# ScalarE's group sums written to the SBUF tile directly, without a PSUM bank and a copy

### What does this kernel compute?

```python
idx_i, idx_j = np.triu_indices(32, k=1)
xi = e[:, idx_i, :]                          # e: (512, 32, 64)
xj = e[:, idx_j, :]
left = jnp.einsum('bpd,pde->bpe', xi, W)     # W: (496, 64, 64)
z = jnp.sum(left * xj, axis=-1)              # (512, 496)
h = jnp.concatenate([z, dense_ctx], axis=1)  # (512, 512)
h = jnp.maximum(h @ W_top1 + b_top1, 0.0)    # 512
h = jnp.maximum(h @ W_top2 + b_top2, 0.0)    # 256
y = h @ W_top3                               # 1
```

### What was edited?

ScalarE's `accum_out` points into `sums` instead of the PSUM bank `acc`, the copy at the end of each part is gone with its semaphore, the fold waits for ScalarE's last sum, and from the third part on ScalarE waits ahead of its first group, not ahead of the copy, for the fold that frees its buffer of `sums`. The PSUM bank stays under another name for its use at the start.

```diff
-                if part:
-                    act.wait_ge(act_summed, part)
+                if part >= 2:
+                    act.wait_ge(folded, part - 1)
                 for j, g in enumerate(g for p, g in GOES["A"] if p == part):
                     act.wait_ge(left_taken, SLOT["main", part, g] + 1)
                     for e in range(16):
                         half, i, o = e // 8, e // 2 % 4, e % 2
                         k = 64 * i + 32 * half + 2 * PLACE[g][1] + o
                         p = prod_act[:, (NACT * part + j) % ACT_BUFS, e, :]
-                        op = act.activation(p, p, ACT.Copy, accum_out=acc[:, k:k + 1])
+                        op = act.activation(p, p, ACT.Copy, accum_out=sums[:, part % 2, k:k + 1])
                     op.then_inc(act_added, 1)
-                if part >= 2:
-                    act.wait_ge(folded, part - 1)
-                act.wait_ge(act_added, NACT * (part + 1))
-                act.activation(sums[:, part % 2, :2 * P].rearrange("p (k r) -> p k r", r=32)[:, :, :2 * NACT],
-                               acc[:, :2 * P].rearrange("p (k r) -> p k r", r=32)[:, :, :2 * NACT],
-                               ACT.Copy).then_inc(act_summed, 1)
...
             def fold(part):
-                pe.wait_ge(act_summed, part + 1)
+                pe.wait_ge(act_added, NACT * (part + 1))
```

More of the change, by code:

```diff
@@ L302, in build @@
         zsum = ctx.enter_context(nc.psum_tensor("zsum", [P, BANK], F32))
-        acc = ctx.enter_context(nc.psum_tensor("acc", [P, BANK], F32))
+        spread_more = ctx.enter_context(nc.psum_tensor("spread_more", [P, BANK], F32))
         ids_loaded = sem("ids_loaded")
@@ L324, in build @@
         act_added = sem("act_added")
-        act_summed = sem("act_summed")
         dve_summed = sem("dve_summed")
@@ L340, in spread @@
         def spread(i):
-            return (zsum, acc)[i // 4][:HOT_P, PB * (i % 4):PB * (i % 4) + PB]
+            return (zsum, spread_more)[i // 4][:HOT_P, PB * (i % 4):PB * (i % 4) + PB]
         def zsums(pair):
```

### What does the profiler show before the change?

The page is one execution under the profiler, slowest core; times in us unless marked ns, Lnnn a source line. Parts: engine busy times, 40 slices in busy tenths (PEclk is TensorE's granted clock), DMA queues, the critical chain, the costliest instruction groups (busy, mean ns, idle before and its releaser), DMA issues.

```text
span 278.3 us, 6804 instructions
## 1 busy us (share of the span) xinstructions
PE 229.4 (82%) x2136; PEld 145.2 (52%) x2136; DVE 191.3 (69%) x245; ACT 180.3 (65%) x1669; POOL 143.2 (51%) x181
## 2 busy tenths in 40 slices
PE   4824979878879686998878799789979875999996
PEld 4713754545566442355456446465346643555685
DVE  4910556667668665676686666956966856799993
ACT  0000197789970748999991498897789182979970
POOL 5772145556545445555552555255657475386800
PEclk9985889999999799799799989988988995999999
DMA  6999954011011001100000001010000000000000
GB/s 196 372 364 292 324 184 133 19 24 26 17 21 19 18 19 19 27 16 20 19 19 12 19 19 27 5 27 19 20 12 19 12 21 10 4 0 3 2 2 0
DMA packets 11065, 16.54 MB, mean 59 GB/s; under 512 B 3715, under 2 KB 3718, under 8 KB 10902
## 3 DMA queue, kind: packets, MB, share of 16 engines
q1 hardware_dynamic: 7190, 12.17, 12.9%
q0 software_dynamic: 3840, 3.94, 7.0%
HBM read 16.10 MB, written 0.00 MB: 58 GB/s over the span
## 4 chain that ended last, share of the span: by engine, by line
PE 56%; DVE 21%; issue 13%; another core or an unknown queue 9%; DVEq 0%
PE left L650 18%; PE left L660 16%; PE zsum L674 8%; DVE prod_col L533 7%; DVE prod_act L511 6%; PE left L630 4%; PE left L726 3%; DVE prod_col L529 2%; PE zsum L700 2%; PE left L736 1%; DVE sums L563 1%; DVE prod_col L483 1%; DVE prod_pool L511 1%; PE left L745 1%
## 5 line engine op out<-in xcount | busy, mean ns | idle before, releaser
L457 ACT ACTIVATE prod_act<-prod_act 128x64 f32<-128x64 f32 x832 | 173.4, 339 | 50.4 <-DVE prod_act L511 38.1
L408 POOL DMA_INDIRECT rows<-tbl_dram,ids x120 | 113.3, 944 | 109.2 <-DVE prod_col L533 37.8
L457 ACT ACTIVATION_READ_ACCUMULATOR prod_act<-prod_act 128x1 f32 x832 | 161.7, 251 | 3.2 <-issue 2.6
L533 DVE TENSOR_TENSOR prod_col<-left,xt 128x1024 f32<-128x1024 f32 (+3 forms) x75 | 64.0, 876 | 37.5 <-remote 20.6
L660 PE MATMUL left<-xt,w 64*128 64x128 f32 x944 | 72.5, 291 | 18.2 <-issue 5.4
L660 PEld LDWEIGHTS left<-xt,w 64*128 64x128 f32 x944 | 63.4, 197 | 41.7 <-issue 15.1
L650 PE MATMUL left<-w,xt 64*128 64x512 f32 x276 | 75.5, 644 | 9.7 <-DVE prod_col L529 5.8
L511 DVE TENSOR_TENSOR prod_act<-left,rows 128x1024 f32<-128x1024 f32 x52 | 62.4, 1216 | 12.0 <-PE left L650 6.8
L650 PEld LDWEIGHTS left<-w,xt 64*128 64x128 f32 x276 | 23.9, 194 | 33.1 <-issue 12.2
L674 PE MATMUL zsum<-prod_col,selector 128*32 128x256 f32 x472 | 36.7, 413 | 3.3 <-issue 3.2
L420 POOL TENSOR_TENSOR prod_pool<-prod_pool 128x512 f32<-128x512 f32 (+4 forms) x45 | 27.3, 606 | 11.2 <-DVE prod_pool L511 8.3
(11 more groups left out here) (42 smaller groups left out, 101.2 us busy)
## 6 DMA issues: line engine op xcount, KB each, us to landing
w<-pair_w_dram SPq DMA_DIRECT2D x32, 256.0 KB, 4.8
rows<-tbl_dram,ids POOLq DMA_INDIRECT x120
z<-tbl_dram SPq DMA_DIRECT2D x4, 256.0 KB
w<-tbl_dram SPq DMA_DIRECT2D x4, 256.0 KB
w<-w_top_dram SPq DMA_DIRECT2D x1, 1024.0 KB
w<-w_top_dram SPq DMA_DIRECT2D x1, 512.0 KB
dense<-dense_t_dram SPq DMA_DIRECT2D x16, 2.0 KB
ids<-ids_dram SPq DMA_DIRECT2D x1, 64.0 KB, 2.2
```

Source lines behind the costliest of these rows:

```text
L408: pool.indirect_dma_start(out=rows[:, part % ROW_BUFS, n, h, :], out_offset=None, in_=a[f"tbl_{f}"], in_offset=bass.IndirectOffsetOnAxis(a ...
L457: op = act.activation(p, p, ACT.Copy, accum_out=acc[:, k:k + 1])
L533: op = dve.tensor_tensor(out[:, :, i:i + count, :], inp[:, :, i:i + count, :], other, ALU.mult)
```

### What were the times without the change?

| what | value |
|---|---|
| time, median of 3 runs | 277.36 us (277.13 to 278.82) |
| the profiled execution: its time, its span | 280.08 us, 278.3 us |
| TensorE matmul busy | 229.4 us (82%) |
| VectorE busy | 191.3 us (69%) |
| ScalarE busy | 180.3 us (65%), 1669 instructions |
| GpSimd busy | 143.2 us (51%) |

### What was predicted before the run?

The prediction took TensorE and VectorE to set the pace in turn, not ScalarE on average. Copies saved nothing and SBUF stores cost nothing, so the terms summed to zero: 277.5 us, between 276.3 and 280.8.

### What happened to the run time?

Run time went up by 0.91%.

| what | before | after |
|---|---|---|
| time, median of 42 runs each | 279.44 us (274.52 to 282.98) | 280.72 us (277.45 to 284.20) |
| mean of the same 42 runs | 279.29 us | 280.72 us |
| ratio after to before | | 1.0091, 95% interval 1.0062 to 1.0119 |
| span of the profiled execution | 278.3 us | 275.9 us |
| ScalarE busy | 180.3 us | 203.4 us |

The kernel became slower by 0.5 to 0.9%. The means of all runs differ by 1.42 us (0.5%), with a standard error of 0.41 us. The profiled execution of after happens to be shorter than that of before. One execution differs from the next by several microseconds, so the spans of two traces don't show a change of this size; their stages do.

A forecast was written before the change was run, and what follows sets the result against it.

The forecast's parts named there:

- no change: Whole kernel: spacing of sums likeliest stays and the sum is zero, 277.5 us; within 1% given 0.62.
- the copies are worth nothing: Four copies, 1.4 us in all: three inside ScalarE's idle time, the last one's saving of about 0.4 us falling into slack.
- ScalarE matters at the last fold and not on average: ScalarE, idle for 50.4 us, does not bound the kernel on average; it matters at the last fold and through its ring.
- they are pipelined, and a store that lands a little later should hide: 832 one-element stores moved to SBUF: sums start about 0.20 us apart, one lasts 0.25 us or more, so spacing stays.
- The rival that was named: At the end, SBUF stores add 0.05 us to each of 62 pairs; 2 us left, about 281 us; slower by over 1%: 0.31.
- the idle time: In the rival's sum, 0.35 us of ScalarE's idle time ahead of the last group, taken off 3.1 us.
- the ring of six product buffers: Between VectorE and ScalarE: in the rival, the ring holds VectorE up earlier, taking the time to about 281 us.

### Why was the prediction wrong?

The forecast was "no change", 277.5 us with a range of 276.3 to 280.8; the kernel became slower, by a ratio of 1.0091 (1.0062 to 1.0119) or, over the means of all runs, by 1.42 us with a standard error of 0.41. That the measured 280.72 us still lies inside the range says little for the forecast: it lies 3.2 us above 277.5, of which 2.1 us are only that the kernel before took 279.44 us over 42 runs and not the 277.36 us of the three runs that the forecast started from.

**What held.** The forecast said that the copies are worth nothing, since TensorE, which works in order, ends last ahead of the last fold (the matmuls that add the sums of ScalarE, VectorE and GpSimd into `zsum`). With the stores left in PSUM and the copies taken out, so that ScalarE's sums are left out of the folds, the stretch from VectorE's last product for ScalarE to the last fold was 4.26 us, the same as before. VectorE's last sums, which the fold waits for too, also ended later than the copy before (269.83 against 269.73 us). It also held that ScalarE matters at the last fold and not on average: ScalarE's busy time rose by 23 us, from 180.3 to 203.4, and the mean time by 1.4.

**The step that failed: "they are pipelined, and a store that lands a little later should hide".** It did not hide. Starts of successive sums went from 0.20 to 0.24 us apart (198 to 239 ns), all of it between the accumulator's read, which stores the sum, and the next ACTIVATE (0.05 to 0.10 us). With the store alone moved to a scratch tile of SBUF, and all waits and copies as before, the spacing was 0.24 us as well. That instructions overlap was no argument: the read is one of the instructions in the pipe, and its shortest record was 153 ns with a PSUM destination (before) and 185 ns with one in SBUF (after). The Trainium skill, on the page "ScalarE: Activation LUTs" (section "Step-by-step: what each stage is for"), says that PSUM is the lower-latency destination for ScalarE; the trace agrees, by those 32 ns, and shows besides that the spacing of such reads follows, by 41 ns a sum.

**What it cost.** This is the main cause of the outcome that the runs show: in the last of the four parts of the batch ScalarE's sums came later than TensorE was ready, and the last fold waited 0.70 us for them where before it had waited for nothing. The stretch from the last product to the fold went from 4.26 to 5.12 us. The terms: ScalarE began its last group 1.12 us later after the product (1.15 against 0.03, as it was still at the group before) and took 0.52 us longer over it (3.92 against 3.40), less 0.78 us that the copy and TensorE's slack had taken between the last sum and the fold (0.83 against 0.05): 0.86 us, or 0.87 before rounding. With only the last part's stores in SBUF the wait was the same 0.70 us; with only the first three parts' stores there it was zero. With the stores in PSUM and four idle ACTIVATEs of 1 us each ahead of the last group, the fold came 3.4 us later and the kernel took 5.3 us more (by medians; 1.6 us of it arose behind the fold, where the granted clock fell), so lateness there does reach the end.

**The rival that was named, and its size.** The forecast named the right mechanism as its strongest way to the other side and priced it at about 281 us: 0.05 us for each of 62 sums, 3.1 us, and 2 us after the slack. The price per sum was near (0.041). The term that was mis-sized is the idle time, of which it took off only the 0.35 us ahead of the last group. After, ScalarE ran its last six groups of 16 sums without a pause: the first five took 3.82 us each, where before they took 3.37 us without their idle time, and with the last one the six took 2.8 us longer. Before, ScalarE had been idle for 1.15 us among these groups, in pauses of 0.13, 0.54, 0.13 and 0.35 us, and these took up part of the 2.8. Less the 0.8 us of the copy and the slack, the rival's 2 us became 0.87. A second term of that sum, the ring of six product buffers between VectorE and ScalarE holding VectorE up, was not there: VectorE found its buffer free by 1.86 us or more throughout.

**What stays open.** The traces account for 0.87 us at the fold and 0.1 us behind it; the means differ by 1.42 us, with a standard error of 0.41. The remaining 0.45 us is about that error. Whether ScalarE's slower pace in the first three parts costs some of it isn't shown, nor that the last part alone pays in time: with only the first three parts' stores in SBUF the mean of six runs lay 0.9 us above before (standard error 0.8), with only the last part's 0.1 us (0.7). The scatter of the runs goes with the clock that TensorE was granted: of the 44 runs of after with a clock on record, the 11 with the lowest mean clock (0.902 to 0.920 of full speed) took 282.2 us on average, the 11 with the highest (0.937 to 0.951) 278.9 us. Whether the change moves that clock was not tried.

### What carries over to other kernels?

When an engine issues hundreds of short instructions in a row, price a change of operand by the spacing of their starts: 41 ns seem small, but over 832 sums they took 23 us of idle time from ScalarE. Idle time on average does not pay for it at the place where another engine waits for the last of a batch: there, look at whether each of the last groups starts at once after its input, take off the idle time ahead of every one of them, and count only the delay that is then carried over from group to group. An extra pass such as the copy may be free, and its removal worth nothing, if an engine that works in order is busy until after the pass has ended.

### What did the runs show of the hardware?

The destination of ScalarE's accumulator read sets the pace of such sums: about 198 ns from start to start with PSUM, 239 ns with SBUF, for 64 elements each, in every kernel that stored them so.

The faster pace was not all usable in the two traces compared. Before, ScalarE waited 14.1 us in 29 gaps that nothing in the profile explains, after 5.4 us in 13. (The kernel with the copy and a scratch tile in SBUF had 11.6 us in 8, of which one gap was 8.4 us.) In the view of what ScalarE waited for, before (us in total, times, longest):

```profile
ACT prod_act L457 <- issue: 14.1, 29, 2.1
```

and after:

```profile
ACT prod_act L456 <- issue: 5.4, 13, 0.8
```

Over 12 groups without a pause for input (from 102.9 to 146.0 us before, 103.6 to 150.9 after) a group took 3.59 us before and 3.95 after, a difference of 0.36 us, and not the 0.66 us that 16 times 41 ns make. What these gaps are stays open.

TensorE's clock fell after the longest wait at the fold: behind 3.28 us without a matmul, where ScalarE was made late by four idle ACTIVATEs, it was granted 0.50 of full speed, its lower level of 1.2 GHz, from 279 to 282 us, and 0.97 in the next us. In the traces with waits of 0.70 and 2.12 us it stayed at 1.00 to the end.

The Trainium skill, on the page "ScalarE: Activation LUTs" (section "What ACT_TABLE_LOAD costs"), gives an ACTIVATE with immediate scale and bias 186 ns and 0.833 ns per element; for 64 elements that makes an estimate of 239 ns, and the trace of after agrees with a mean of 241. In the trace of before the shortest took 245 ns and the mean was 339 ns, as the records there grew along each run of sums.
